# Graph attention on one core: the order of the beginning, first queries, first scores and first values

## The chip, the cores and the metric

One core of a Trainium2 chip runs the whole program. The metric is the device time in microseconds of one execution. The median of three runs of the kernel before is 1126.77 us (1125.39, 1126.77 and 1127.44).

## The reference

For 8 graphs of 1024 nodes with 256 features and 8 heads of 32:

```python
q = (x @ Wq.T + bq)   # k and v likewise, then split into 8 heads
logits = einsum('bhqd,bhkd->bhqk', q, k) / sqrt(DK)
logits = logits + log(clip(adj, ADJ_MIN, None))[:, None, :, :]
attn = softmax(logits, axis=-1)
out = einsum('bhqk,bhkd->bhqd', attn, v)
out = out @ Wo.T + bo
return layer_norm(x + out, gamma, beta)
```

## The kernel before, in words

The work goes in 32 pairs of 128-row query tiles, four pairs (PPB) to a batch. A pair has 16 units, one head and one of the two tiles each, in the order of the table ORDER (heads 0, 4, 3, 5, 2, 1 first). A unit j is one score of 128x1024 on TensorE (L577, two matmuls, two banks of `score` in turn), the logits on VectorE (L875: score plus the logarithm of the adjacency tile, negated, with its row minimum), the exponential on ScalarE (L756), transposes back through TensorE (L606) with copies out on ScalarE and VectorE (L810, L958), and the products with the values (L635). Two heads are turned with VectorE's transpose (L890) and regrouped by 16 DMAs a pair (L341). Scores run AHEAD = 3 units ahead of the unit that is being transposed, exponentials two.

The projections of x to keys, queries and values run on TensorE in float32r halves: every weight and every x is split into a high part (ScalarE, L716 and L724) and a low part (VectorE, L822 and L829), and each output is six matmuls of 128x512 (L515), or twelve of 128x256 for values (L526). ScalarE writes the high part of a key or query (L737), VectorE the low part (L842, semaphore `proj_done`). In the loop, batch b + 1 is projected while batch b is attended to. x comes in two halves of 512 tokens.

Batch 0 has no loop to hide behind, and the code around the change is its beginning. FIRST_ORDER lists (half, output) with outputs 0 and 1 the keys, 2 and 3 the queries; FIRST_VALUES lists the four value outputs. All twelve go one after the other into six banks named `proj`, which the score banks and two of the ring banks alias. Half 0 is in `x_raw`, half 1 in `x_raw1`. Keys go from SBUF to SBUF, four DMAs to a head (`place_keys`, L354, semaphores `k_placed`). Queries go to HBM (`store_first`, L349) and come back regrouped (`load_q_early`, L315: the first four heads, then two more, and `load_q_late`, L320). POOL clips each adjacency tile (L1011), ScalarE takes its logarithm (L750). ADJ_SLOTS = 3 adjacency tiles have a buffer; tile 1 is used from unit 6 on, its logarithm stands ahead of unit 3's work on ScalarE (LOG_STEP).

Every DMA of the program is issued by the SP queue, in the order in which its code stands, and an issue behind a wait waits with it. Each other engine likewise runs its own list in order. So the order of the beginning is written by hand, once per engine: SP (L289 to L394), TensorE (L532 to L559 and L658), ScalarE (L726 to L764) and VectorE (L831 to L881).

Of the kernel before, what the change touches and what calls it, by code (L numbers as in the profile page):

```python
# [10 lines left out]
P = 128  # L11
# [10 lines left out]
HALVES = 2  # L22
TOK = N // HALVES
TT = TOK // P
OUTS = 6

STORES = (0, 2, 4, 5)

FIRST_ORDER = ((0, 0), (1, 0), (0, 2), (0, 1), (1, 1), (0, 3), (1, 2), (1, 3))
FIRST_VALUES = ((0, 4), (0, 5), (1, 4), (1, 5))  # L30


QT = 2
PAIR = QT * P
# [7 lines left out]
AHEAD = 3  # L42
# [4 lines left out]
ADJ_SLOTS = 3  # L47
# [89 lines left out]
def graph_attention(nc, x, xT, adj, wqT, wkT, wvT, woT, bq, bk, bv, bo, gamma, beta, out):  # L137
# [10 lines left out]
    with ExitStack() as ctx:  # L148
# [10 lines left out]
        bv_row = sb("bv_row", [P, D])  # L159
        bo_row = sb("bo_row", [P, D])  # L160
# [47 lines left out]
        ring = [ctx.enter_context(nc.psum_tensor(f"ring{s}", [P, TOK], F32)) for s in range(RING)]  # L208

        attn = ctx.enter_context(nc.psum_tensor("attn", [P, TOK], F32))  # L210

        weights_in = [sem(f"weights_in_{n}") for n in "kqv"]
        biases_in = sem("biases_in")
# [67 lines left out]
        def _(sp):  # L281
            def load_weights(i, w):
                sp.dma_start(w_raw[i][:], w.rearrange("(c p) n -> p c n", p=P)).then_inc(weights_in[i], 16)

            def load_x(raw, b, h):
                sp.dma_start(raw[:], xT.rearrange("b (c p) t -> p b c t", p=P)
                             [:, bass.ds(b, 1), :, h * TOK:(h + 1) * TOK].rearrange("p o c t -> p (o c) t")).then_inc(xT_loaded[h], 16)

            load_weights(0, wkT)  # L289
            load_x(x_raw, 0, 0)  # L290
            load_x(x_raw1, 0, 1)
            load_weights(1, wqT)
            sp.dma_start(bk_col[:], bk).then_inc(biases_in, 16)
            sp.dma_start(bq_col[:], bq).then_inc(biases_in, 16)
            load_weights(2, wvT)
            sp.dma_start(bv_row[:], bv.partition_broadcast(P)).then_inc(biases_in, 16)
            for row, vec in ((bo_row, bo), (gamma_row, gamma), (beta_row, beta)):
                sp.dma_start(row[:], vec.partition_broadcast(P)).then_inc(consts_in, 16)
            sp.dma_start(wo[:], woT.rearrange("(c p) n -> p c n", p=P)).then_inc(consts_in, 16)

            def load_k(heads, b):

# [48 lines left out]
            def place_keys(head):  # L351

                for strip in range(GROUPS):
                    sp.dma_start(k_stack[strip * DK:(strip + 1) * DK, head, :].bitcast(F32),  # L354
                                 k_first[head % QH:P:QH, head // QH, strip // 2, :].bitcast(F32)
                                 ).then_inc(k_placed[head], 16)

            def store_first(n, first, last, sem):

                h, o = FIRST_ORDER[n]  # L360
                sp.wait_ge(proj_done, n + 1)
                store_parts(o, o % DC, slice(h * TOK + first, h * TOK + last),
                            (k_out if o < 2 else q_out)[h][:, o % DC, :, first:last], sem)

            for n in range(QT):
                load_adj(n)

            sp.wait_ge(x_lo_ready, 1)
            load_x(x_raw, 1, 0)
            sp.wait_ge(proj_done, 2)  # L370
            place_keys(0)
            store_first(2, 0, PAIR, first_stored[0])
            sp.wait_ge(proj_done, 5)
            place_keys(4)
            store_first(5, 0, PAIR, first_stored[1])
            sp.wait_ge(first_stored[0], 16 * 2)
            load_q_early(0, 0)
            place_keys(3)
            sp.wait_ge(first_stored[1], 16 * 2)
            load_q_early(0, 1)  # L380
            place_keys(5)
            place_keys(2)
            place_keys(1)
            load_q_late(0)
            place_keys(7)
            place_keys(6)

            store_first(2, PAIR, TOK, queries_stored)
            store_first(5, PAIR, TOK, queries_stored)
            store_first(6, 0, TOK, queries_stored)  # L390
            store_first(7, 0, TOK, queries_stored)
            for n in range(QT, ADJ_SLOTS):
                load_adj(n)
            sp.wait_ge(queries_stored, 16 * 8)  # L394

            def store_projection(g, b, i, n):
# [110 lines left out]
        def _(pe):  # L507
# [23 lines left out]

            first_x = ((x_hi, x_lo), (x_hi1, x_lo1))  # L532
            for n, (h, o) in enumerate(FIRST_ORDER):
                if n < HALVES:
                    pe.wait_ge(x_hi_ready, h + 1)
                    pe.wait_ge(x_lo_ready, h + 1)

                pe.wait_ge(w_hi_ready, o // 2 + 1)
                pe.wait_ge(w_lo_ready, o // 2 + 1)
                if n >= OUTS:  # L540

                    pe.wait_ge(proj_done, n - OUTS + 1)
                channel_projection(proj[:, n % OUTS, :], *first_x[h], o)
            pe.wait_ge(w_hi_ready, 3)
            pe.wait_ge(w_lo_ready, 3)
            for v, (h, o) in enumerate(FIRST_VALUES):
                n = len(FIRST_ORDER) + v

                pe.wait_ge(proj_done, n - OUTS + 1)
                value_projection(proj[:, n % OUTS, :], *first_x[h], o)  # L550


            pe.wait_ge(proj_done, OUTS * HALVES)
            pe.wait_ge(ident_ready, 1)
            pe.wait_ge(consts_in, 16 * 4)

            def scores(g, b, j, first):

                head, t = unit(j)  # L559
# [95 lines left out]
                                          wo[:, quad, :], start=(quad == 0), stop=(quad == QUADS - 1))  # L655
                mm.then_inc(out_proj_ready, 1)

            for j in range(AHEAD):  # L658
                scores(0, 0, j, True)

            def attend(g, b, i, has_prev, has_cur, has_next, projecting):
                first = not has_prev
# [47 lines left out]
        def _(act):  # L710
# [8 lines left out]
            def split_x(raw, b, h):  # L719
                act.wait_ge(xT_loaded[h], 16 * (b + 1))  # L720
                if b > 0:

                    act.wait_ge(proj_ready, OUTS * (HALVES * b + h))
                nc.scalar.activation((x_hi1 if raw is x_raw1 else x_hi)[:], raw[:], ACT.Copy).then_inc(x_hi_ready, 1)  # L724
# [33 lines left out]
                                     accum_out=row_sum[head // QH][g % 2][:, t, head % QH:head % QH + 1]  # L758
                                     ).then_inc(probs_ready, 1)

            split_x(x_raw, 1, 0)
            log_adjacency(0, 0)
            for j in range(EXP_AHEAD):
                exponential(0, j)  # L764

            def copy_inverse(g, quad):
                act.wait_ge(inv_broadcast, QUADS * g + quad + 1)
# [50 lines left out]
        def _(dve):  # L818
# [34 lines left out]
            for n, (h, o) in enumerate(FIRST_ORDER):  # L853
# [1 line left out]
                    split_weights(2)  # L855
                dst = (k_out if o < 2 else q_out)[h][:, o % DC]
                low_part(dst[:, 1, :], dst[:, 0, :], proj[:, n % OUTS, :], n + 1, o)
            for v, (h, o) in enumerate(FIRST_VALUES):
                n = len(FIRST_ORDER) + v
                kt = TT * h + 2 * (o - 4)  # L860
                values_out(v_sb[:, :, kt:kt + 2, :].rearrange("p q s d -> p s q d"), proj[:, n % OUTS, :], n + 1)

            def logits(g, j):

# [6 lines left out]
                if back_g >= 0 and turned(back_j):  # L871
# [4 lines left out]
                                               NEVER, ALU.add, ALU.min,  # L876
                                               neg_max[j % LSLOTS][:]).then_inc(logits_ready, 1)

            split_x(x_raw, 1, 0)
            for j in range(AHEAD):  # L880
                logits(0, j)  # L881

            def turn(g, j):

# [213 lines left out]
```

## Time and profile before

| what | value |
|---|---|
| median of three runs | 1126.77 us |
| the profiled execution | 1127.01 us |
| its span | 1125.2 us |
| TensorE busy | 1092.7 us (97%) |
| VectorE busy | 1024.2 us (91%) |
| ScalarE busy | 1016.2 us (90%) |
| POOL busy | 426.2 us (38%) |
| DMA queue of SP | 272.17 MB, 77.3% of 16 engines |

Times below are microseconds from the start of the span. A row of the timeline shows when an instruction started, how long it took, engine, line and operation, and in brackets the idle time before it on its engine with what ended it. PE is TensorE, PEld its weight loads, DVE VectorE, ACT ScalarE, SPq the DMA issues of the SP queue. Matmuls are pipelined: from the start of one to the start of the next is what it costs, and that is shorter than its own duration.

### The profile page before, as it was taken

To read this page: it belongs to the slowest core of one execution; us is meant where nothing else is said; L and a number is where in the kernel's file an instruction comes from. 1 tells how busy PE (TensorE), PEld (TensorE's weight loads), DVE (VectorE), ACT (ScalarE), POOL (GpSimd) and SP (SyncE) were. 2 spreads that over 40 slices of the span, in tenths; PEclk is the share of its full clock that TensorE was granted. 3 is DMA by queue.
4 is the path that set the end of the run, shared out by engine and by line. 5 is a ranking of instruction groups with operands and counts; after the bars stand their busy time and mean duration, and the time that the engine had idled before them with its cause. 6 is when DMAs were issued, how large, how long until landed. Compare 5 with 4: busy or idle time off the path is not lost. (4 is left out here: it accounts for less than half of the span.)

```text
span 1125.2 us, 25089 instructions
## 1 busy us (share of the span) xinstructions
PE 1092.7 (97%) x9344; PEld 791.2 (70%) x9344; DVE 1024.2 (91%) x1786; ACT 1016.2 (90%) x1812; POOL 426.2 (38%) x355
## 2 busy tenths in 40 slices
PE   6799999999999999999999999999999999999997
PEld 5467777777767677777677777677777777766664
DVE  4789999999999999999999999999999999989995
ACT  3799999999889999999999999999999999889994
POOL 2022244442244432444422444433344441344433
PEclk9899999999999999999999999999999999999999
DMA  8997699777986689876898758996689776975444
GB/s 260 284 288 211 205 303 289 237 236 248 268 300 225 198 272 311 272 232 196 275 340 269 216 194 293 290 298 207 196 310 287 248 225 214 289 227 154 137 125 104
DMA packets 156999, 273.77 MB, mean 243 GB/s; under 512 B 16080, under 2 KB 90320, under 8 KB 156880
## 3 DMA queue, kind: packets, MB, share of 16 engines
q1 hardware_dynamic: 156880, 272.17, 77.3%
q8 instruction: 76, 1.25, 0.4%
q14 instruction: 43, 0.35, 0.1%
HBM read 122.16 MB, written 78.64 MB: 178 GB/s over the span
## 5 line engine op out<-in xcount | busy, mean ns | idle before, releaser
L875 DVE CUSTOM_DVE_ANT_0 neg_logits<-score,adj_log 128x1024 f32<-128x1024 f32 x512 | 617.0, 1211 | 51.9 <-PE score L577 50.6
L756 ACT ACTIVATE neg_logits<-neg_logits,neg_max 128x1024 f32<-128x1024 f32 x512 | 592.7, 1158 | 48.2 <-DVE neg_max L875 43.2
L606 PEld LDWEIGHTS ring<-ident,neg_logits 128*128 128x128 f32 x3072 | 357.8, 140 | 133.4 <-issue 74.3
L606 PE MATMUL ring<-ident,neg_logits 128*128 128x128 f32 x3072 | 450.0, 276 | 1.0 <-ACT probs_T L810 0.9
L810 ACT COPY probs_T<-ring 128x512 f32<-128x512 f32 x576 | 319.0, 584 | 29.3 <-PE ring L606 27.9
L1011 POOL TENSOR_SCALAR adj_log<-adj_log 128x1024 f32<-128x1024 f32 x64 | 177.7, 2777 | 354.3 <-DMA adj_log<-adj 354.3
L577 PE MATMUL score<-k_stack,q_early 128*128 128x512 f32 x768 | 270.1, 434 | 13.7 <-DMA q_early<-q_parts 5.7
L635 PE MATMUL attn<-probs_T,v_sb 128*32 128x256 f32 x4096 | 273.5, 385 | 0.2
L635 PEld LDWEIGHTS attn<-probs_T,v_sb 128*32 128x32 f32 x4096 | 107.5, 109 | 93.0 <-issue 48.8
L890 DVE STREAM_TRANSPOSE turned_probs<-neg_logits 128x1024 f32<-128x1024 f32 x128 | 158.6, 1239 | 3.8 <-DMA probs_T<-turned_probs 3.8
L1045 POOL COPY inv_wide<-inv_sum 128x256 f32<-128x256 f32 x64 | 25.5, 399 | 320.2 <-DVE inv_sum L897 320.2
L958 DVE COPY probs_T<-ring 128x512 f32<-128x512 f32 x192 | 130.9, 682 | 14.2 <-PE ring L606 14.1
L577 PEld LDWEIGHTS score<-k_stack,q_early 128*128 128x128 f32 x768 | 120.2, 192 | 25.4 <-DVE neg_max L875 13.3
L756 ACT ACTIVATION_READ_ACCUMULATOR neg_logits<-neg_logits,neg_max 128x1 f32 x512 | 100.3, 196 | 0.0
L577 PE MATMUL score<-k_stack,q_late 128*128 128x512 f32 x256 | 94.2, 449 | 1.5 <-DVE neg_max L875 1.1
L1032 POOL TENSOR_SCALAR normed<-resid,mean_var,rstd 128x256 f32<-128x256 f32 x62 | 75.8, 1229 | 5.5 <-POOL rstd L1022 5.4
L750 ACT ACTIVATE adj_log<-adj_log 128x1024 f32<-128x1024 f32 x64 | 68.0, 1063 | 0.1
L654 PE MATMUL ring<-wo,attn_T 128*128 128x256 f32 x256 | 62.8, 388 | 0.6 <-DVE attn_T L903 0.6
L654 PEld LDWEIGHTS ring<-wo,attn_T 128*128 128x128 f32 x256 | 45.9, 189 | 16.5 <-issue 11.3
L515 PE MATMUL ring<-x_hi,w_hi 128*128 128x512 f32 x112 | 47.0, 420 | 0.0
L577 PEld LDWEIGHTS score<-k_stack,q_late 128*128 128x128 f32 x256 | 41.0, 191 | 4.7 <-DVE neg_max L875 2.2
L515 PE MATMUL ring<-x_lo,w_hi 128*128 128x512 f32 x112 | 44.2, 394 | 0.0
(62 smaller groups left out, 840.1 us busy)
## 6 DMA issues: line engine op xcount, KB each, us to landing
probs_T<-turned_probs SPq DMA_DIRECT2D x512, 128.0 KB, 3.9
adj_log<-adj SPq DMA_DIRECT2D x64, 512.0 KB, 6.0
k_parts<-proj_out SPq DMA_DIRECT2D x56, 512.0 KB, 5.5
q_parts<-proj_out SPq DMA_DIRECT2D x56, 512.0 KB, 5.4
k_stack<-k_parts SPq DMA_DIRECT2D x28, 1024.0 KB, 7.1
q_early<-q_parts SPq DMA_DIRECT2D x32, 512.0 KB, 5.7
x_raw<-xT SPq DMA_DIRECT2D x16, 512.0 KB, 6.4
q_early<-q_parts SPq DMA_DIRECT2D x32, 256.0 KB, 3.0
```

The source lines that it names most:

```text
L515: mm = nc.tensor.matmul(bank, wp[w][:, c, m * P:(m + 1) * P], xp[:, c, :], start=(s == 0), stop=(s == len(terms) - 1))
L577: mm = nc.tensor.matmul(score[j % 2][:, n * TOK:(n + 1) * TOK], queries[:, t * P:(t + 1) * P], k_stack[:, head, n * TOK:(n + 1) * TOK], st ...
L606: mm = nc.tensor.transpose(bank[:, k * P:(k + 1) * P], neg_logits[j % LSLOTS][:, kt * P:(kt + 1) * P], ident[:])
L635: mm = nc.tensor.matmul(attn[hh * DK:(hh + 1) * DK, 0:PAIR], v_sb[:, quad, kt, hh * DK:(hh + 1) * DK], probs, start=(kt == 0), stop=(kt == ...
L654: mm = nc.tensor.matmul(ring[bank_of(g + 1, ("out", t))][:, 0:D], attn_T[quad][:, t * P:(t + 1) * P], wo[:, quad, :], start=(quad == 0), s ...
L756: nc.scalar.activation(neg_logits[j % LSLOTS][:], neg_logits[j % LSLOTS][:], ACT.Exp, bias=neg_max[j % LSLOTS][:], scale=-1.0, accum_out=r ...
L810: nc.scalar.copy(probs_T[head // QH][:, head % QH, half * HK:(half + 1) * HK, t * P:(t + 1) * P], ring[bank_of(g, use)][:, :].rearrange("p ...
L875: nc.vector.tensor_tensor_reduce(neg_logits[j % LSLOTS][:], score[j % 2][:], adj_log[(QT * g + t) % ADJ_SLOTS][:], -1.0, NEVER, ALU.add, A ...
L890: nc.vector.transpose(turned_probs[:, :, TURNED_HEADS.index(head), :, t, :].rearrange("p g k r -> p k g r"), neg_logits[j % LSLOTS][:].rea ...
L958: nc.vector.tensor_copy(probs_T[head // QH][:, head % QH, half * HK:(half + 1) * HK, t * P:(t + 1) * P], ring[bank_of(g, use)][:, :].rearr ...
L1011: nc.gpsimd.tensor_scalar(tile[:], tile[:], ADJ_MIN, None, ALU.max).then_inc(adj_clipped, 1)
L1032: ins = nc.gpsimd.tensor_scalar(normed[:, t, :], resid[:, t, :], mean_var[:, t, 0:1], rstd[:, 1, t:t + 1], ALU.subtract, ALU.mult)
```

## The change

It touches batch 0's beginning alone. The order of the projections becomes keys, both queries, keys of half 0, and so on. On the SP queue the second half of x moves behind the queries' weights and the three biases; one adjacency tile is loaded at first instead of two; the constants of the end go behind it; the first queries are stored and loaded ahead of most key placements; and the load of batch 1's first x half and of adjacency tile 1 move behind the placements of four heads. On TensorE the values go behind the first scores, into the three ring banks and `attn`: score 0, values 0 and 1, score 1, values 2 and 3, score 2. VectorE follows that order. The split of batch 1's first half moves behind two exponentials on ScalarE and behind three logits on VectorE. No instruction is added or removed.

```diff
-FIRST_ORDER = ((0, 0), (1, 0), (0, 2), (0, 1), (1, 1), (0, 3), (1, 2), (1, 3))
+FIRST_ORDER = ((0, 0), (0, 2), (0, 3), (1, 0), (0, 1), (1, 1), (1, 2), (1, 3))
...
+        first_banks = ring + [attn]
...
             load_x(x_raw, 0, 0)
-            load_x(x_raw1, 0, 1)
             load_weights(1, wqT)
             sp.dma_start(bk_col[:], bk).then_inc(biases_in, 16)
             sp.dma_start(bq_col[:], bq).then_inc(biases_in, 16)
+            sp.dma_start(bv_row[:], bv.partition_broadcast(P)).then_inc(biases_in, 16)
+            load_x(x_raw1, 0, 1)
             load_weights(2, wvT)
-            sp.dma_start(bv_row[:], bv.partition_broadcast(P)).then_inc(biases_in, 16)
...
-            for n in range(QT):
-                load_adj(n)
-
+            load_adj(0)
+            load_constants()
+            store_first(1, 0, PAIR, first_stored[0])
+            store_first(2, 0, PAIR, first_stored[1])
+            sp.wait_ge(proj_done, 4)
+            place_keys(0)
+            sp.wait_ge(first_stored[0], 16 * 2)
+            load_q_early(0, 0)
+            sp.wait_ge(first_stored[1], 16 * 2)
+            load_q_early(0, 1)
+            sp.wait_ge(proj_done, 6)
+            place_keys(4)
+            place_keys(3)
+            place_keys(5)
             sp.wait_ge(x_lo_ready, 1)
             load_x(x_raw, 1, 0)
-            sp.wait_ge(proj_done, 2)
-            place_keys(0)
-            store_first(2, 0, PAIR, first_stored[0])
-            sp.wait_ge(proj_done, 5)
-            place_keys(4)
-            store_first(5, 0, PAIR, first_stored[1])
-            sp.wait_ge(first_stored[0], 16 * 2)
-            load_q_early(0, 0)
-            place_keys(3)
-            sp.wait_ge(first_stored[1], 16 * 2)
-            load_q_early(0, 1)
-            place_keys(5)
+            load_adj(1)
             place_keys(2)
             place_keys(1)
             load_q_late(0)
...
-                if n < HALVES:
+                if h not in [half for half, _ in FIRST_ORDER[:n]]:
                     pe.wait_ge(x_hi_ready, h + 1)
                     pe.wait_ge(x_lo_ready, h + 1)
...
-            for j in range(AHEAD):
-                scores(0, 0, j, True)
+            def first_values(v):
+                if v < 2:
+                    pe.wait_ge(proj_done, 5 + v)
+                value_projection(first_banks[v][:, :], *first_x[FIRST_VALUES[v][0]], FIRST_VALUES[v][1])
+            pe.wait_ge(proj_done, len(FIRST_ORDER))
+            scores(0, 0, 0, True)
+            pe.wait_ge(w_hi_ready, 3)
+            pe.wait_ge(w_lo_ready, 3)
+            first_values(0)
+            first_values(1)
+            scores(0, 0, 1, True)
+            first_values(2)
+            first_values(3)
+            scores(0, 0, 2, True)
...
-            split_x(x_raw, 1, 0)
             log_adjacency(0, 0)
             for j in range(EXP_AHEAD):
                 exponential(0, j)
+            split_x(x_raw, 1, 0)
...
+            logits(0, 0)
+            first_values(0)
+            first_values(1)
+            logits(0, 1)
+            first_values(2)
+            first_values(3)
+            logits(0, 2)
             split_x(x_raw, 1, 0)
-            for j in range(AHEAD):
-                logits(0, j)
```

The stores of the remaining queries follow the new numbers of the outputs, and the third adjacency tile is loaded at the same place as before. The split of half 1 of x still stands ahead of the split of the queries' weights, on ScalarE and on VectorE.

The SP queue, from the first adjacency load on, before:

```order
L329 DMA adj_log<-adj 128x1024 x2
L286 DMA x_raw<-xT 128x2x512
L354 DMA k_stack<-k_first 32x1024 x4
L349 DMA q_parts<-q_out 128x2x256 x2
L354 DMA k_stack<-k_first 32x1024 x4
L349 DMA q_parts<-q_out 128x2x256 x2
L315 DMA q_early<-q_parts 128x4x256
L354 DMA k_stack<-k_first 32x1024 x4
L315 DMA q_early<-q_parts 128x2x256
L354 DMA k_stack<-k_first 32x1024 x12
```

The same queue after the change, from the fourth constant on:

```order
L302 DMA wo<-woT 128x2x256
L352 DMA q_parts<-q_out 128x2x256 x4
L357 DMA k_stack<-k_first 32x1024 x4
L318 DMA q_early<-q_parts 128x4x256
L318 DMA q_early<-q_parts 128x2x256
L357 DMA k_stack<-k_first 32x1024 x12
L287 DMA x_raw<-xT 128x2x512
L332 DMA adj_log<-adj 128x1024
L357 DMA k_stack<-k_first 32x1024 x8
L323 DMA q_late<-q_parts 128x2x256
```

The second q_early load has 4 placements ahead of it instead of 12, and the x load and one adjacency load stand behind 16 instead of ahead of all.

VectorE's list around the first logits (L848 and L855 write values, L829 and L836 the low part of x), before:

```order
L848 TENSOR_TENSOR v_sb<-proj,bv_row 128x2x2x128 x4
L829 TENSOR_TENSOR x_lo<-x_raw,x_hi 128x1024
L875 ISA neg_logits0,neg_max0<-score0,adj_log0 128x1024
L875 ISA neg_max0 128x1
L875 ISA neg_logits1,neg_max1<-score1,adj_log0 128x1024
L875 ISA neg_max1 128x1
L875 ISA neg_logits2,neg_max2<-score0,adj_log0 128x1024
L875 ISA neg_max2 128x1
```

and after:

```order
L882 ISA neg_logits0,neg_max0<-score0,adj_log0 128x1024
L882 ISA neg_max0 128x1
L855 TENSOR_TENSOR v_sb<-ring0,bv_row 128x2x2x128
L855 TENSOR_TENSOR v_sb<-ring1,bv_row 128x2x2x128
L882 ISA neg_logits1,neg_max1<-score1,adj_log0 128x1024
L882 ISA neg_max1 128x1
L855 TENSOR_TENSOR v_sb<-ring2,bv_row 128x2x2x128
L855 TENSOR_TENSOR v_sb<-attn,bv_row 128x2x2x128
L882 ISA neg_logits2,neg_max2<-score0,adj_log0 128x1024
L882 ISA neg_max2 128x1
```

The four value outputs moved from ahead of the three logits to between them, and the split of x from ahead of the first to behind the third.

## Rows read from the trace of the kernel before

**Rows 1.** Busy time by stretch: from:to, length, engines with counts, PEclk, DMA, GB/s.

```profile
31.00:41.00 10.00, 7.24 (x20) 5.16 (x21) 6.17 (x10) 5.08 (x9) 0.00 (x0) 0.50 0.94 227
60.00:100.00 40.00, 40.00 (x354) 29.57 (x353) 36.73 (x63) 36.79 (x66) 7.93 (x6) 1.00 0.78 235
100.00:170.00 70.00, 70.00 (x618) 50.76 (x617) 66.12 (x116) 65.74 (x118) 26.91 (x22) 1.00 0.80 254
```

**Rows 2.** Timeline, SP queue's loads at the start.

```profile
1.22 0.96 SPq L286 DMA_DIRECT2D x_raw<-xT  x2
...
3.88 0.43 SPq L283 DMA_DIRECT2D w_raw<-wvT  x1
...
7.75 1.35 SPq L286 DMA_DIRECT2D x_raw<-xT  x1
```

**Rows 3.** Timeline, split of x half 1 and of the queries' weights.

```profile
7.58 1.06 ACT L724 ACTIVATE x_hi<-x_raw 128x1024 fp32r<-128x1024 f32 x1 [1.17 <-DMA x_raw<-xT]
...
9.82 0.68 DVE L822 SCALAR_TENSOR_TENSOR w_lo<-w_raw,w_hi 128x512 fp32r<-128x512 f32 x1
```

**Rows 4.** Timeline of TensorE, projections and the first scores.

```profile
7.78 0.77 PE L515 MATMUL proj<-x_hi,w_hi 128*128 128x512 f32 x1 [7.78 <-DVE x_lo L829]
...
10.05 0.63 PE L515 MATMUL proj<-x_hi,w_lo 128*128 128x512 f32 x1
...
10.48 0.63 PE L515 MATMUL proj<-x_hi,w_hi 128*128 128x512 f32 x1
...
13.81 0.40 PE L515 MATMUL proj<-x_hi,w_lo 128*128 128x512 f32 x1
...
21.43 0.39 PE L515 MATMUL proj<-x_hi,w_lo 128*128 128x512 f32 x1
...
33.08 2.05 PE L577 MATMUL score<-k_stack,q_early 128*128 128x512 f32 x4 [5.66 <-DMA q_early<-q_parts]
```

**Rows 5.** Timeline of VectorE, low part of the last first projection.

```profile
22.59 0.75 DVE L842 SCALAR_TENSOR_TENSOR q_out<-proj,bqs_col,q_out 128x512 fp32r<-128x512 f32 x1 [0.65 <-ACT q_out L737]
```

**Rows 6.** Timeline of the SP queue from the first placement on.

```profile
14.78 2.47 SPq L354 DMA_DIRECT2D k_stack<-k_first  x4
...
26.73 7.97 SPq L354 DMA_DIRECT2D k_stack<-k_first  x12
...
46.70 1.26 SPq L329 DMA_DIRECT2D adj_log<-adj  x1
51.37 0.37 SPq L286 DMA_DIRECT2D x_raw<-xT  x1
51.78 0.98 SPq L349 DMA_DIRECT2D k_parts<-proj_out  x2
53.85 1.75 SPq L315 DMA_DIRECT2D q_early<-q_parts  x2
...
69.28 0.58 SPq L329 DMA_DIRECT2D adj_log<-adj  x1
```

**Rows 7.** Landing of the four q_early loads up to 62 us.

```profile
DMA to landing us min/median/max: 5.0/6.1/7.9
```

**Rows 8.** Landing of the four x_raw loads up to 62 us.

```profile
DMA to landing us min/median/max: 4.1/5.0/8.9
```

**Rows 9.** Timeline of VectorE, logits 2 and 3 and the loop's first low part.

```profile
37.03 1.23 DVE L875 CUSTOM_DVE_ANT_0 neg_logits<-score,adj_log 128x1024 f32<-128x1024 f32 x1 [0.23 <-PE score L577]
...
38.18 1.22 DVE L875 CUSTOM_DVE_ANT_0 neg_logits<-score,adj_log 128x1024 f32<-128x1024 f32 x1
...
43.04 0.75 DVE L842 SCALAR_TENSOR_TENSOR proj_out<-ring,bk_col,proj_out 128x512 fp32r<-128x512 f32 x1 [1.06 <-ACT proj_out L737]
```

**Rows 10.** Timeline, clip of adjacency tile 3 on POOL and its logarithm on ScalarE.

```profile
73.95 2.77 POOL L1011 TENSOR_SCALAR adj_log<-adj_log 128x1024 f32<-128x1024 f32 x1 [10.57 <-DMA adj_log<-adj]
...
77.66 1.06 ACT L750 ACTIVATE adj_log<-adj_log 128x1024 f32<-128x1024 f32 x1
```

More of the change, by code:

```diff
@@ L294, in _, with load_constants @@
             sp.dma_start(bq_col[:], bq).then_inc(biases_in, 16)
+            sp.dma_start(bv_row[:], bv.partition_broadcast(P)).then_inc(biases_in, 16)
+            load_x(x_raw1, 0, 1)
             load_weights(2, wvT)
-            sp.dma_start(bv_row[:], bv.partition_broadcast(P)).then_inc(biases_in, 16)
-            for row, vec in ((bo_row, bo), (gamma_row, gamma), (beta_row, beta)):
-                sp.dma_start(row[:], vec.partition_broadcast(P)).then_inc(consts_in, 16)
-            sp.dma_start(wo[:], woT.rearrange("(c p) n -> p c n", p=P)).then_inc(consts_in, 16)
+            def load_constants():
+                for row, vec in ((bo_row, bo), (gamma_row, gamma), (beta_row, beta)):
+                    sp.dma_start(row[:], vec.partition_broadcast(P)).then_inc(consts_in, 16)
+                sp.dma_start(wo[:], woT.rearrange("(c p) n -> p c n", p=P)).then_inc(consts_in, 16)
             def load_k(heads, b):
@@ L386, in _ @@
             place_keys(6)
+            store_first(1, PAIR, TOK, queries_stored)
             store_first(2, PAIR, TOK, queries_stored)
-            store_first(5, PAIR, TOK, queries_stored)
             store_first(6, 0, TOK, queries_stored)
             store_first(7, 0, TOK, queries_stored)
-            for n in range(QT, ADJ_SLOTS):
-                load_adj(n)
+            load_adj(2)
             sp.wait_ge(queries_stored, 16 * 8)
@@ L543, in _ @@
                 channel_projection(proj[:, n % OUTS, :], *first_x[h], o)
[L544 to L555, printed above, removed]
             def scores(g, b, j, first):
@@ L656, in output_projection @@
                 mm.then_inc(out_proj_ready, 1)
-            for j in range(AHEAD):
-                scores(0, 0, j, True)
+            def first_values(v):
[12 more added lines that the diff above has]
+            scores(0, 0, 2, True)
+            pe.wait_ge(ident_ready, 1)
+            pe.wait_ge(consts_in, 16 * 4)
+            pe.wait_ge(proj_done, OUTS * HALVES)
             def attend(g, b, i, has_prev, has_cur, has_next, projecting):
@@ L857, in _, with first_values @@
                 low_part(dst[:, 1, :], dst[:, 0, :], proj[:, n % OUTS, :], n + 1, o)
-            for v, (h, o) in enumerate(FIRST_VALUES):
-                n = len(FIRST_ORDER) + v
+            def first_values(v):
+                h, o = FIRST_VALUES[v]
                 kt = TT * h + 2 * (o - 4)
-                values_out(v_sb[:, :, kt:kt + 2, :].rearrange("p q s d -> p s q d"), proj[:, n % OUTS, :], n + 1)
+                values_out(v_sb[:, :, kt:kt + 2, :].rearrange("p q s d -> p s q d"), first_banks[v][:, :], len(FIRST_ORDER) + v + 1)
             def logits(g, j):
```

## The prediction, made before the change was timed

> **What bounds the kernel now.** I read the busy time by stretch first. After 60 us TensorE is booked for the whole stretch, and VectorE and ScalarE for over nine tenths of it [rows 1]; nothing there is touched, so what the change does to the time is the microseconds by which the pipeline enters that state sooner or later, if no later queue takes them back. Second, the timeline of the beginning. Three things are to be seen. (a) The first score starts at 33.08, after 5.66 us in which TensorE waited for q_early [rows 4]. (b) The SP queue issues without a pause worth naming from 14.78 to 47.96, and then, but for 3.4 of waiting for stored queries and 1.1 for a score, to 69.28 [rows 6]. (c) TensorE's clock: six matmuls of a projection are 0.43 us apart at 10.05 and 10.48, which is the level of 1.2 GHz; from 13.81 to 21.43 33 steps take 7.62, 0.23 each, the level of 2.4 [rows 4]; from 31 to 41 us, after that idle time, the granted clock is 0.50, the lower level [rows 1].
>
> **The change, step by step** (times in us from the span's start).
>
> *Second half of x later.* x_raw1 was the second of two loads at 1.22; now the weights of the queries, two biases and bv_row go ahead, and it is issued where w_raw of the values was, at 3.9 [rows 2]. That is 2.2 later. ScalarE waited 1.17 for this load [rows 3]. Its landing moves by something between nothing and 2.2; I take 1.6, near the upper end, since 385 KB now go ahead of it. ScalarE and VectorE still split this half before they split the weights of the queries, so w_lo of the queries ends not at 10.50 [rows 3] but at 12.1. Before, the second projection used the keys' weights and could start at 10.48 [rows 4]; now it is a query and waits until 12.1. Cost: 1.6.
>
> *Projections.* The clock rose by 13.8, 6 us after the first matmul at 7.78, with no break between [rows 4]. Now the run breaks at 10.7. Bounds: it rises as before, at 13.8, or 6 us after 12.1, at 18.1. I take 17.3, nearer to the second: after the restart at 33.08, with breaks in it, it was low until 41 [rows 1, 4]. So projections two and three run at 6 x 0.43 = 2.6 each and end at 14.7 and 17.3; the other five take 6 x 0.23 = 1.4 each and end at 24.2. Before, the last ended at 21.7 [rows 4].
>
> *Queries to HBM and back.* From the start of a projection's last matmul to the end of its low part are 21.43 to 23.34, 1.9 [rows 4, 5]. The third is done at 16.9 + 1.9 = 18.8, the fourth at 18.5 + 1.9 = 20.4. The SP queue stores both queries by 20.0, places the keys of head 0 (4 issues, 2.5 [rows 6]) from 20.4 to 22.9, and issues the two q_early loads at 22.9 and 23.5, end 24.1. The stores of this size, issued ahead of the key placements as before, are not last. The landing of the loads lies between 5.0 and 7.9, median 6.1 [rows 7]: 29.6. Gain: the first score starts 3.5 sooner.
>
> *Values behind scores.* Before, 48 value matmuls followed the projections' last one of 21.43 and ended by 27.4 (33.08 less its 5.66), inside the wait for q_early, at no cost [rows 4]. That cover is gone: TensorE is idle from 24.2 to 29.6, and 24 of them stand between scores 0 and 1, 24 between 1 and 2. The idle time is 5.4, against 5.66 before, so I take it that the clock falls again. Back after 6 us of unbroken work (bounds: not fallen at all, or 8 us as before): 35.6. Values 0 and 1 take 24 x 0.215 = 5.2, half of the 0.43 for half the columns; values 2 and 3 take 24 x 0.115 = 2.8. Score 0 29.6 to 30.5, values to 35.7, score 1 36.2, values to 38.9, score 2 39.4. VectorE's logits start some 0.4 behind a score at the high clock, so logits 2 run from 39.8 to 41.0; before they began at 37.03 and logits 3 at 38.18 [rows 9].
>
> *Split of the next x.* x_raw of batch 1 was loaded at 7.75 [rows 2] and split in VectorE's idle time ahead of logits 0, at no cost. Now it is loaded behind 12 key placements, at 24.1 + 8.0 = 32.1 [rows 6], and split between logits 2 and 3. It adds 1.23 to VectorE's path: logits 3 start at 42.2 instead of 38.18, 4.0 late. Its landing lies between 4.1 and 8.9, median 5.0 [rows 8]; with 6 it is there at 38.1, ScalarE has it split by 40.1, and it hides.
>
> *What is won back.* VectorE idled 1.1 before the loop's first low part at 43.04 [rows 9], since that projection ran at the low clock; the clock is up by then, so 4.0 becomes 2.9. VectorE is also idle for 3.3 of 60 to 100 [rows 1]; of such pauses I count 1.5 as won back, the softest term (between none and 2.9). Sum: +1.4.
>
> *A second chain says the same.* The SP queue gets two loads more to issue after 24 us and starts later: the placements of heads 2 and 1 end at 24.1 + 8.0 + 1.0 + 5.3 = 38.4 instead of 34.7 [rows 6], 3.7 later, so the x load at 51.37, which waits for the stored queries, moves to 55.1. Between the end of the key stores at 52.8 and the q_early issue at 53.85 the queue waited 1.1 for a score; 2.6 remain. From there it issues until 69.28 without a pause [rows 6]; that adjacency load moves to 71.9, its clip from 73.95 + 2.77 = 76.7 to 79.3, and ScalarE's logarithm began at 77.66, 0.9 after it [rows 10]. So ScalarE is held by 2.6 - 0.9 = 1.7 whatever the early gain, 0.3 beyond the sum and within its error. A gain larger than this allows can't pass.
>
> Here a rule speaks against the change. The page "DMA: Bandwidth & Descriptors" of the Trainium skill, section "Rules for kernel authors", says to issue a DMA early, compute, and wait for it late. The x load of 7.75 stood so, 25 us ahead of the first score [rows 2, 4], and the second adjacency tile too; both are now issued close to their use. By that rule the landing of x would show in full, the first rival below; by the sum above it hides behind the values.
>
> The profiled execution took 1127.01; +1.4 gives 1128.4. It stands 0.24 above the median of 1126.77, which is what is compared, so **1128.2**.
>
> **Rivals.** *One, slower: the x load holds both engines.* If it lands 8 or more after its issue it decides. At 8.9, its longest, it is there at 41.0, is split on ScalarE by 42.1 and on VectorE by 43.4, 1.2 behind the sum; the first projection of the loop waits for the same tile, and with the low clock lasting 8 us instead of 6 another 1.0 comes on top. That gives 1129.4 to 1130.4, and with the SP queue's landings longer by as much 1131.5. For it: 12 placements go ahead, and q_early needed up to 7.9. Against: the median of 5.0 [rows 7, 8]. Chance of more than 0.2% slower: 0.33. *Two, faster: the clock is up.* It rises at 13.8 in spite of the break and does not fall in the wait; then the last projection ends at 22.6, q_early lands at 27, and logits 3 start at 36.5 to 37, some 1.5 sooner than before, 2.5 with what is won back. The SP chain leaves none or 0.3 of it; with placements at 0.62 each as at 14.78 rather than 0.66 as at 26.73 [rows 6], 28 of them give 1.2 more: 1125.3. Only with shorter landings as well does it pass 0.2%, near 1124.3. Chance of that: 0.10. *Three, nothing shows:* the steps cancel within a microsecond, 1126 to 1127.5; 0.17.
>
> **Numbers.** 0.2% is 2.25 us, about what a measurement of this kernel can tell from no change. Forecast (0 to 2.25 late, beyond case three) 0.40, case three 0.17, together 0.57 for the same; slower 0.33, faster 0.10. The range reaches into both rivals: 1124.9 to 1131.5.
>
> **What would show it.** ScalarE's second x_hi starts near 9.1, the second projection near 12.1 behind w_lo; q_early's last load is issued near 23.5; the first score starts near 29.6, then two packs of 24 value matmuls, the first at 0.2 us a step; x_lo runs between logits 2 and 3; logits 3 start near 42; the adjacency load of 69.28 stands near 71.9. It is wrong if the second projection starts at once behind the first, if the values run at 0.115, or if logits 3 start before 38.2; then the time should fall.

## The result and the profile after

The change made the kernel slower: 1130.51 us, median of 9 runs, against 1126.06, median of 9 runs of the kernel before. The ratio is 1.0039 with a 95% interval of 1.0028 to 1.0051. The profiled execution took 1131.08 us, its span is 1129.3. Line numbers after the change are other ones: L875 became L882, L577 L566, L842 L849, L354 L357.

Where the time went is told by one instruction at several places. ScalarE takes the logarithm of an adjacency tile before unit 3's work of every pair, and splits x once in a while. In the kernel before and after the change the logarithms start at 44.50 and 48.67, 65.18 and 69.22, 77.66 and 82.09, and a later split of x at 164.61 and 168.66. So 4.2 us are lost before 49 us, and 4.0 to 4.4 are found at each later place. Timeline of ScalarE after the change:

```profile
37.37 1.06 ACT L731 ACTIVATE x_hi<-x_raw 128x1024 fp32r<-128x1024 f32 x1 [1.79 <-DMA x_raw<-xT]
...
46.11 0.69 ACT L744 ACTIVATE proj_out<-ring,bk_col 128x512 fp32r<-128x512 f32 x1 [4.01 <-PE ring L517]
...
48.67 1.07 ACT L757 ACTIVATE adj_log<-adj_log 128x1024 f32<-128x1024 f32 x1
...
82.09 1.06 ACT L757 ACTIVATE adj_log<-adj_log 128x1024 f32<-128x1024 f32 x1
...
168.66 1.05 ACT L731 ACTIVATE x_hi<-x_raw 128x1024 fp32r<-128x1024 f32 x1
```

ScalarE waited 4.01 us for the loop's first projection. The timeline of TensorE shows why:

```profile
11.76 0.77 PE L517 MATMUL proj<-x_hi,w_hi 128*128 128x512 f32 x1 [1.13 <-DVE w_lo L829]
...
16.92 0.39 PE L517 MATMUL proj<-x_hi,w_hi 128*128 128x512 f32 x1
...
23.67 0.40 PE L517 MATMUL proj<-x_hi,w_lo 128*128 128x512 f32 x1
27.55 1.19 PE L566 MATMUL score<-k_stack,q_early 128*128 128x512 f32 x2 [3.49 <-DMA q_early<-q_parts]
28.54 0.41 PE L528 MATMUL ring<-w_hi,x_hi 128*128 128x256 f32 x1
...
30.46 0.29 PE L528 MATMUL ring<-w_hi,x_hi 128*128 128x256 f32 x1
...
36.66 0.70 PE L566 MATMUL score<-k_stack,q_early 128*128 128x512 f32 x2 [0.47 <-issue]
37.20 1.03 PE L595 MATMUL ring<-ident,neg_logits 128*128 128x128 f32 x8
42.30 1.22 PE L566 MATMUL score<-k_stack,q_early 128*128 128x512 f32 x2 [4.06 <-DMA k_stack<-k_first]
43.31 0.63 PE L517 MATMUL ring<-x_hi,w_hi 128*128 128x512 f32 x1
```

The first score starts 5.5 us sooner than at 33.08 [rows 4], and at 36.66, its fourth score, TensorE is 2.8 us ahead of the kernel before (39.50). Then the fifth score (unit 4, head 2) waits 4.06 us for the keys of head 2. Behind that wait stand the loop's first projection and the transposes, and TensorE's clock falls: a granted clock of 0.50 in 41 to 47, and matmuls of 0.63. Two rows of busy time by stretch after the change, and a third for 10 to 20 us, columns as in [rows 1]:

```profile
27.00:31.00 4.00, 3.45 (x16) 3.29 (x17) 1.23 (x2) 0.84 (x1) 0.00 (x0) 0.57 1.05 208
41.00:47.00 6.00, 4.71 (x12) 3.63 (x13) 2.38 (x4) 1.99 (x4) 1.80 (x1) 0.50 1.05 243
10.00:20.00 10.00, 8.87 (x28) 6.60 (x27) 5.29 (x8) 3.63 (x7) 2.78 (x1) 1.00 0.38 124
```

The last row is the other half of the story. From 10 to 20 us the DMA engines are now busy for 0.38 of the time, at 124 GB/s. The clock's column reads 1.00 in it, but the steps of 0.43 us between the projections' matmuls up to 16.6 are those of the lower level: in this stretch the level is read from the steps. The same stretch in the kernel before:

```profile
10.00:20.00 10.00, 10.00 (x37) 8.01 (x36) 5.44 (x9) 4.66 (x7) 5.52 (x2) 1.00 0.85 282
```

The 1 MB of the x and adjacency loads left that empty stretch for one in which the engines are busy for 1.03 to 1.05. The timeline of the SP queue after the change (start, duration of the issues):

```profile
16.19 3.30 SPq L352 DMA_DIRECT2D q_parts<-q_out  x4
20.02 2.47 SPq L357 DMA_DIRECT2D k_stack<-k_first  x4
22.53 1.26 SPq L318 DMA_DIRECT2D q_early<-q_parts  x2
23.83 7.51 SPq L357 DMA_DIRECT2D k_stack<-k_first  x12
31.39 0.58 SPq L287 DMA_DIRECT2D x_raw<-xT  x1
32.01 0.51 SPq L332 DMA_DIRECT2D adj_log<-adj  x1
32.57 5.89 SPq L357 DMA_DIRECT2D k_stack<-k_first  x8
...
56.42 0.37 SPq L287 DMA_DIRECT2D x_raw<-xT  x1
...
73.69 0.58 SPq L332 DMA_DIRECT2D adj_log<-adj  x1
```

The keys of head 2 are the first four of the eight at 32.57. In the kernel before they stood second of the three heads issued from 26.73 on, so from about 29.4 [rows 6]. The four landed 5.9 us after their issue in the median, where those of 29.3 to 31.9 took 3.7 before. The row of the DMA view after the change, 32.5 to 35.4 us, whose columns are KB each and the median us from issue to landing:

```profile
k_stack<-k_first SPq DMA_DIRECT2D x4, 128.0 KB, 5.9
```

The x load at 56.42, which waits until the stored queries have landed, and the adjacency load at 73.69 stood at 51.37 and 69.28 [rows 6]. The timeline of VectorE after the change begins:

```profile
36.37 1.21 DVE L882 CUSTOM_DVE_ANT_0 neg_logits<-score,adj_log 128x1024 f32<-128x1024 f32 x1
...
38.46 1.23 DVE L836 TENSOR_TENSOR x_lo<-x_raw,x_hi 128x1024 fp32r<-128x1024 f32 x1 [0.87 <-ACT x_hi L731]
39.60 1.22 DVE L882 CUSTOM_DVE_ANT_0 neg_logits<-score,adj_log 128x1024 f32<-128x1024 f32 x1
...
43.55 1.22 DVE L882 CUSTOM_DVE_ANT_0 neg_logits<-score,adj_log 128x1024 f32<-128x1024 f32 x1 [1.57 <-PE score L566]
...
46.83 0.75 DVE L849 SCALAR_TENSOR_TENSOR proj_out<-ring,bk_col,proj_out 128x512 fp32r<-128x512 f32 x1 [2.05 <-ACT proj_out L744]
```

Logits 2 are 0.7 sooner than before, logits 3 are 1.4 later (38.18 [rows 9]) because of the split between them, and the loop's first low part is 3.8 later (43.04).

### The profile page after: what moved, and what is told of

It reads as the page before. It is cut to its first block and busy times, and to the rows that moved or that the text cites. A ratio compares the mean times of both kernels' runs of the same rounds, so it can differ in the third digit from the quotient of the medians.

```text
span 1129.3 us, 25089 instructions
## 1 busy us (share of the span) xinstructions
PE 1095.8 (97%) x9344; PEld 793.2 (70%) x9344; DVE 1023.6 (91%) x1786; ACT 1016.4 (90%) x1812; POOL 426.1 (38%) x355
## 5 line engine op out<-in xcount | busy, mean ns | idle before, releaser
L882 DVE CUSTOM_DVE_ANT_0 neg_logits<-score,adj_log 128x1024 f32<-128x1024 f32 x512 | 616.6, 1210 | 53.0 <-PE score L566 51.6
L566 PE MATMUL score<-k_stack,q_early 128*128 128x512 f32 x768 | 269.4, 433 | 14.4 <-DMA k_stack<-k_first 4.1
L566 PEld LDWEIGHTS score<-k_stack,q_early 128*128 128x128 f32 x768 | 119.8, 191 | 25.5 <-DVE neg_max L882 11.8
L566 PE MATMUL score<-k_stack,q_late 128*128 128x512 f32 x256 | 94.2, 449 | 1.5 <-DVE neg_max L882 1.1
L566 PEld LDWEIGHTS score<-k_stack,q_late 128*128 128x128 f32 x256 | 41.0, 191 | 4.7 <-DVE neg_max L882 2.2
```

Source lines behind the costliest of these rows:

```text
L566: mm = nc.tensor.matmul(score[j % 2][:, n * TOK:(n + 1) * TOK], queries[:, t * P:(t + 1) * P], k_stack[:, head, n * TOK:(n + 1) * TOK], st ...
L882: nc.vector.tensor_tensor_reduce(neg_logits[j % LSLOTS][:], score[j % 2][:], adj_log[(QT * g + t) % ADJ_SLOTS][:], -1.0, NEVER, ALU.add, A ...
```

## The experiments

Three theories stood at first. **K**: the keys of head 2 come late, since two 512 KB loads and their issues stand ahead of them. **V**: the values between the scores cost it. **S**: the late start does, with x half 1 behind the biases and still split ahead of the queries' weights. Each kernel was timed in alternation with the kernel before; the ratios are to it. In the diffs `-` is the change; in that of kernel 8 it is the kernel before. Kernels 1 to 4, 5 to 8 and 9 to 12 ran on three chips, on which the kernel before had medians of 1125.49, 1126.06 and 1125.81. A ratio takes all the runs and is not exactly the quotient of two medians.

**1. Both loads early again.**

```diff
             load_adj(0)
             load_constants()
+            load_adj(1)
+            sp.wait_ge(x_lo_ready, 1)
+            load_x(x_raw, 1, 0)
...
             place_keys(5)
-            sp.wait_ge(x_lo_ready, 1)
-            load_x(x_raw, 1, 0)
-            load_adj(1)
             place_keys(2)
```

> The change, with the x load of batch 1 and adjacency tile 1 issued early again, behind the constants. Theory K (the keys of head 2 arrive late, because two 512 KB loads and their two issues stand ahead of them; unit 4's score waits 4.06 us for them at 42.30 and the clock falls there): the wait of unit 4's score for k_stack shrinks from 4.06 to under 1 us, the score starts at 38 to 39, the clock stays up, and the time falls by 4 to 5 us against the change, to 1125 to 1126.5. Theory V (the values between the first scores cost it): no change, 1130 to 1131. Theory S (the late second half of x and the lost clock at the start cost it): no change, 1130 to 1131.

1128.20 us, ratio 1.0021 (1.0010 to 1.0032). Unit 4's score starts at 38.70 and waits for nothing, the clock stays up, and the logarithm that stood at 48.67 is at 44.49, where it was before the change. So the wait and its 4.2 us are gone. But only about half shows in the time, 1128.20 where theory K had 1125 to 1126.5. The 4.2 us come back by 45 and 2 are lost again at 75: VectorE's turn waits for the regroup DMAs. Its timeline:

```profile
75.63 1.25 DVE L902 STREAM_TRANSPOSE turned_probs<-neg_logits 128x1024 f32<-128x1024 f32 x1 [2.16 <-DMA probs_T<-turned_probs]
```

This points to a second limit behind the first, the SP queue's.

**2. The queries' weights split ahead of x half 1,** on ScalarE and on VectorE.

```diff
             split_x(x_raw, 0, 0)
-            split_x(x_raw1, 0, 1)
             split_weights(1)
+            split_x(x_raw1, 0, 1)
```

> The change, with the queries' weights split ahead of the second half of x on ScalarE and VectorE. The second projection then starts near 10.5 instead of 11.76. Theory S: the clock rises at 13.6 instead of 16.8, the projections end 2 us sooner, and the whole 3 to 4 us come back: 1126.5 to 1127.5. Theory K: the queries go out 1 to 2 us sooner, and with them all key placements, so unit 4's score starts 1 to 2 us sooner: 1128.5 to 1129.5. Theory V: 1 us or less.

1129.75 us, ratio 1.0033 (1.0022 to 1.0044), which can't be told from the change. The profile did what was expected: no gap between the first and the second projection, the clock up at 14, the first score at 25.42. But in the timeline of TensorE unit 4's score still waits, now until 40.81:

```profile
40.81 0.82 PE L566 MATMUL score<-k_stack,q_early 128*128 128x512 f32 x2 [3.52 <-DMA k_stack<-k_first]
```

The score starts 1.5 us sooner than in the change, and nothing of that is seen in the time. S alone fails.

**3. The values ahead of score 0 again,** on TensorE and VectorE, still in the ring banks.

```diff
+            first_values(0)
+            first_values(1)
+            first_values(2)
+            first_values(3)
             pe.wait_ge(proj_done, len(FIRST_ORDER))
             scores(0, 0, 0, True)
-            first_values(0)
-            first_values(1)
             scores(0, 0, 1, True)
-            first_values(2)
-            first_values(3)
             scores(0, 0, 2, True)
```

> The change, with the four value projections ahead of score 0 again, still into the ring banks. Theory V: logits 1 and 2 start 2 to 3 us sooner, and 2 to 3 us come back: 1127.5 to 1128.5. Theory K: score 0 starts 1.5 to 2 us later, scores 1 and 2 sooner, but unit 4's score still waits for the keys of head 2 until about 42.3: no change within 0.7 us, 1130 to 1131. Theory S: no change.

1130.50 us, ratio 1.0035 (1.0023 to 1.0046). Scores 1 and 2 wait 1.03 and 1.96 us for their own keys, and unit 4's for 2.14. V falls: with the values moved away, scores 1 and 2 wait for keys, so between the scores the values stand in time that would be spent waiting.

**4. Edits 1 and 2 together.**

> Both edits of the first two kernels: early loads and the queries' weights first. Theory K: no wait for keys above 1 us, and the start 1 to 2 us sooner; the SP queue then limits: 1124 to 1125.5, as fast as the kernel before or 1 to 2 us faster. Theory V: 1129 to 1131. Theory S: 1126.5 to 1127.5, no better than with the weights first alone.

1125.82 us, ratio 0.9993 (0.9983 to 1.0003): the whole loss is undone, with values, stores and scores in the change's order. Kernels 2 and 4 differ by the two loads alone and ran on one chip: 1129.75 and 1125.82, 3.9 us, with intervals far apart. This is the cleanest measure of what the late loads cost. At 63.14 the logarithm of the next pair is 2.0 us ahead of the kernel before (65.18), at 77.25 only 0.4: VectorE's turn waits 1.2 us for the regroup, and ScalarE 0.17 for a clip on POOL. Timeline of ScalarE of this kernel:

```profile
77.25 1.06 ACT L757 ACTIVATE adj_log<-adj_log 128x1024 f32<-128x1024 f32 x1 [0.17 <-POOL adj_log L1023]
```

Hence theory **Q**: two limits stand close behind each other, the compute engines' (keys of head 2, clock) and the SP queue's, whose order of loads, stores and regroups has to get through before the second pair can go on. The next three test it.

**5. Edit 4, and the queue's wait for the stored queries moved** from ahead of the x load and key stores of the first pair to ahead of its q_early loads.

```diff
-            sp.wait_ge(queries_stored, 16 * 8)
...
+                    if g == 0:
+                        sp.wait_ge(queries_stored, 16 * 8)
                     sp.wait_ge(scores_ready, UNITS * g + 12)
                     load_q_early(g + 1, 1)
```

> Early loads and the queries' weights first, and the SP queue's wait for the stored queries moved from ahead of the x load and the key stores of the first pair to ahead of its q_early loads. Theory Q (two limits: with the keys in time the compute engines are 2.0 us ahead of the kernel before at 63 us, and the SP queue's regroup and adjacency loads of the first pair take all but 0.4 back): the regroup starts 1 to 1.5 us sooner than 56.15, VectorE's wait for it (1.2 us) goes, and the time is 1 to 1.5 us below that without this edit, 1124 to 1125 where the kernel before takes 1125.5. Rival L (the landing of the stored queries, at 51.97, holds the q_early loads just as well, since they now wait for it): 0.3 us or less, 1125.5 to 1126.

1125.29 us beside 1126.06, ratio 0.9989 (0.9979 to 0.9999). The regroup starts at 53.99 instead of 56.15, 2.2 sooner, but its last twelve issues now take 10.64 us instead of 9.62, and the adjacency load behind them is only 0.9 sooner, at 68.95. VectorE's wait shrinks to 1.0. The gain on kernel 4, some 0.4 us by the ratios, lies within both intervals and between what Q (1 to 1.5 us) and rival L (0.3 or less) had, so it does not decide between them.

**6. The kernel before with that wait moved.**

> The kernel before with that one wait moved. Its q_early loads at 53.85 waited for a score, not for the queue. Both theories: no change within 0.5 us. If it is faster by over 1 us, the SP queue limited the kernel before as well, and the slack of 0.9 us read at the logarithm was no slack.

1125.84 us, ratio 1.0001 (0.9989 to 1.0013). Its profiled execution has no wait of VectorE for the regroup, and the clip ends 0.3 us ahead of the logarithm (0.9 in the kernel before). Its adjacency load is 2.5 us sooner (66.74) and its time is the same, so the queue did not limit the kernel before.

**7. The change with that wait moved.**

> The change with that one wait moved, the keys of head 2 still late. Theory Q: the compute engines are 4.1 us late at 48 us by themselves and the SP queue's chain ends within 0.3 us of them, so freeing the queue alone gives nothing or at most 0.5 us: 1130 to 1131. If the queue's chain alone made the loss, 1.5 us or more come back: 1129 or less.

1130.23 us, ratio 1.0044 (1.0029 to 1.0058): nothing back. Unit 4's score waits 4.14 us for its keys. In its profiled execution the clock was up when the second projection started at 12.61 (0.23 a step) and did not fall ahead of the first scores; the wait for keys was there all the same, so the clock is not its cause.

**8. The kernel before with the two loads late,** and nothing else of the change.

```diff
-            for n in range(QT):
-                load_adj(n)
-
-            sp.wait_ge(x_lo_ready, 1)
-            load_x(x_raw, 1, 0)
+            load_adj(0)
...
             place_keys(5)
+            sp.wait_ge(x_lo_ready, 1)
+            load_x(x_raw, 1, 0)
+            load_adj(1)
             place_keys(2)
```

> The kernel before with one part of the change alone: the x load of batch 1 and adjacency tile 1 moved behind the placement of four heads. Theory K: the keys of head 2 land late here too, unit 4's score waits 1 us or more for k_stack where it waited for none, the split of x waits as well, and the stored queries land 2 to 3 us later than 51.37, so that this part alone costs 2.5 to 4 us: 1128 to 1129.5. Theory V or S (the cost lies in the new order of the projections and values): within 1 us of 1125.5.

1129.55 us, ratio 1.0033 (1.0020 to 1.0045). This one part makes nearly the whole loss of 1.0039 by itself. The way is partly another: here the split of x stands ahead of logits 0 on both engines, so ScalarE and VectorE stand still until x is there. Timeline of ScalarE of this kernel:

```profile
34.84 1.06 ACT L723 ACTIVATE x_hi<-x_raw 128x1024 fp32r<-128x1024 f32 x1 [12.46 <-DMA x_raw<-xT]
```

TensorE then waits 3.77 us for logits 0 ahead of its third score, and unit 4's score does not wait for keys, against what was expected. The stored queries land late as well: the x load behind them is at 54.37, 3.0 later than in the kernel before (51.37) and 2.0 sooner than in the change (56.42).

**9 and 10. One of the two loads early,** the adjacency tile or x. For the tile:

```diff
             load_constants()
+            load_adj(1)
...
             load_x(x_raw, 1, 0)
-            load_adj(1)
```

And for x:

```diff
             load_constants()
+            sp.wait_ge(x_lo_ready, 1)
+            load_x(x_raw, 1, 0)
...
             place_keys(5)
-            sp.wait_ge(x_lo_ready, 1)
-            load_x(x_raw, 1, 0)
             load_adj(1)
```

> The change with adjacency tile 1 alone loaded early again; the x load stays behind four heads' keys. Theory K (bytes and issues ahead of the keys of head 2 and of the stored queries count, 512 KB each): unit 4's score waits about half of 4.06, and about half of the 0.2% comes back that both loads early gave: 1129 to 1129.8. Rival A (x alone does it, since its late landing also holds the split): under 0.5 us comes back.

> The change with the x load of batch 1 alone early again; adjacency tile 1 stays late. Theory K: as with the tile alone, half: 1129 to 1129.8. Rival A: x alone gives back all that both gave, 1128.2.

1130.55 us, ratio 1.0037 (1.0024 to 1.0050), and 1128.90 us, ratio 1.0031 (1.0019 to 1.0043). The intervals overlap each other's and those of the change and of edit 1, so neither the half nor the whole is shown for either load; theory K had 1129 to 1129.8 for both, and the tile's median lies above that, x's just below. The profiles show the parts: with the tile early unit 4's score waits 1.77 us for its keys, with x early 3.52; in both VectorE then waits for the regroup, 2.13 and 1.04, and the pair's adjacency load is at 73.26 and 73.15, hardly sooner than 73.69.

**11. The keys of head 2 ahead of the two late loads.**

```diff
+            place_keys(2)
             sp.wait_ge(x_lo_ready, 1)
             load_x(x_raw, 1, 0)
             load_adj(1)
-            place_keys(2)
```

> The change with the keys of head 2 placed ahead of the x and adjacency loads, which stay late. Theory K with theory Q: the wait of unit 4's score for keys goes (under 0.5 us), but x lands 2.5 us later, so the split and logits 3 move from 38.46 and 39.60 to 41 and 42; and the stored queries land as late as in the change, near 56. So at most 1 us comes back: 1129.5 to 1130.5. If the wait of the score for keys were the whole loss, 3 to 4 us would come back: 1127.

1131.21 us, ratio 1.0048 (1.0034 to 1.0061): nothing back at all. Unit 4's score starts at 39.18 with no wait for keys. x is there 2.2 us later instead, and the loop's first projection waits for its low part. The timeline of TensorE:

```profile
42.03 0.47 PE L517 MATMUL ring<-x_hi,w_hi 128*128 128x512 f32 x1 [2.14 <-DVE x_lo L836]
```

So the logarithm of 48.67 comes back by 1.7 us only, to 46.96, still 2.5 behind the kernel before, and at 82.10 ScalarE waits for the clip. Timeline of ScalarE:

```profile
39.57 1.06 ACT L731 ACTIVATE x_hi<-x_raw 128x1024 fp32r<-128x1024 f32 x1 [2.81 <-DMA x_raw<-xT]
...
46.96 1.06 ACT L757 ACTIVATE adj_log<-adj_log 128x1024 f32<-128x1024 f32 x1
...
82.10 1.06 ACT L757 ACTIVATE adj_log<-adj_log 128x1024 f32<-128x1024 f32 x1 [1.01 <-POOL adj_log L1023]
```

How far the clip was behind in the change, the timeline of POOL after the change shows:

```profile
79.01 2.77 POOL L1023 TENSOR_SCALAR adj_log<-adj_log 128x1024 f32<-128x1024 f32 x1 [11.57 <-DMA adj_log<-adj]
```

It ended at 81.78, and the logarithm stood at 82.09 without a wait. K alone fails too. In the change the wait of 4.06 us is what ends last; with it gone, the wait for x keeps 2.5 of the 4.2 us, and the SP queue's chain, which stood 0.3 us behind, brings the logarithm to 82.10, against 82.09 in the change.

**12. The best kernel, edit 5, with the values ahead of score 0.**

> The best kernel so far (loads early, weights first, wait moved) with the values ahead of score 0 again. If the order of the values is of no account in it, as the landing of the keys and then the SP queue's chain set the pace: within 0.7 us of 1125.3. If values between the scores were the good part of the change, it is 1 us or more slower.

1124.44 us beside 1125.81, ratio 0.9987 (0.9976 to 0.9997). It is faster than the kernel before by about 1.4 us, and not told apart from kernel 5. Here as well no cost or gain of the values' place is shown within the intervals.

The two columns in the middle are from the profiled executions, the adjacency load behind the first pair's regroup and the logarithm that needs it:

| kernel | load issued | logarithm | ratio to before |
|---|---|---|---|
| before | 69.28 | 77.66 | 1 |
| best, values first (12) | 67.94 | 76.00 | 0.9987 |
| early, weights, wait (5) | 68.95 | 76.59 | 0.9989 |
| early, weights (4) | 69.83 | 77.25 | 0.9993 |
| before, wait moved (6) | 66.74 | 75.03 | 1.0001 |
| loads early (1) | 71.94 | 79.65 | 1.0021 |
| x early (10) | 73.15 | 80.72 | 1.0031 |
| weights first (2) | 73.21 | 80.93 | 1.0033 |
| before, loads late (8) | 72.54 | 80.36 | 1.0033 |
| values first (3) | 74.32 | 81.72 | 1.0035 |
| tile early (9) | 73.26 | 81.51 | 1.0037 |
| the change | 73.69 | 82.09 | 1.0039 |
| change, wait moved (7) | 71.08 | 78.76 | 1.0044 |
| keys of head 2 first (11) | 74.53 | 82.10 | 1.0048 |

But for 6 and 7 the order of the logarithm is nearly that of the times: 8 stands up to 0.6 us too early, 3 by 0.2 too late, and over the whole table 6.1 us of the column go with 0.0061 of the ratio, 6.9 us. The load's column follows less closely; that of the kernel before is sooner than kernel 4's. 6 and 7 are the two in which the queue was freed alone, and in both the one profiled execution was the fastest or nearly so of its kernel (1123.67 with a median of 1125.84, 1128.44 with 1130.23). Against the spans of the same executions they are no exceptions: from the logarithm to the end of the span are 1046.9 and 1047.8 us in them, 1045.2 to 1048.7 in all fourteen.

How much one execution's beginning can differ from another's, kernel 6 shows. Up to the moved wait its lists are those of the kernel before, yet TensorE's steps became short at 10.58 instead of near 13.7, and its first score started at 30.88, 2.2 us sooner than at 33.08. Its timeline of TensorE:

```profile
10.58 0.39 PE L516 MATMUL proj<-x_lo,w_hi 128*128 128x512 f32 x1
```

So a time read in one profiled execution can be off by as much as the effects looked for; the ratios, over all runs, can't be replaced by it.

## Why the prediction was half right

The range held the time and the second chain was the right place to look, but the forecast, 1128.2 and most likely no difference, was too low by 2.3 us. That the range reached far enough is partly luck: its upper part was made for rival one, a wait for x, with a chance of 0.33, and the time came there by another wait. By its steps:

- *Second half of x later:* 1.6 forecast, 1.3 measured: w_lo of the queries ran at 10.93, the second projection started at 11.76, with the clock not up until 16.9 as chosen (17.3).
- *Queries to HBM and back:* the first score at 29.6, measured 27.55. The mis-sized term is the landing of q_early: 3.9 and 4.3 us, below the 5.0 that was taken as its lower end. They were issued with the DMA engines busy for 0.67 of the time (22 to 24 us), where the first of the kernel before was issued at 0.94. The moved 1 MB is not the reason: with both loads early, in kernel 1, they took 3.8 and 4.1.
- *Values behind scores:* the clock fell in the wait as forecast, but was back at 30.5, 3 us after the restart and not 6. Logits 2 were at 36.37, not 39.8.
- *Split of the next x:* x was split on ScalarE 6.0 us after its issue (6 taken), and VectorE waited 0.87 us for it. Logits 3 were 1.4 late, not 4.0.
- *What was left out:* which keys stand behind the two moved loads. The text counted their 1.0 us of issue in the SP chain, but not that unit 4's score needs the keys of head 2 at 38.2. That is the step that failed. Those keys were 3.7 us from issue to landing before and 5.9 after, they were issued some 3 us later, and the score waited until 42.30, with the clock down behind it. That is also why the 1.1 us did not come that a high clock in the loop's first projection was to give: it ran at 0.50. The place was in reach: the queue's order says which head stands where, and TensorE's that unit 4 is head 2.
- *What is won back:* 1.5 was taken, named the softest term. Nothing was: 4.1 late on VectorE at 47.75, 4.1 on ScalarE at 168.66. VectorE's pauses in 60 to 100 are, in the kernel before, waits for scores (1.9), transposes (1.2) and a projection (0.4), so they can move along with the engines that end them; its busy time in that stretch did not rise after the change (36.73 before, 36.31 after).
- *The second chain:* right in each link, and undersized. The x load behind the stored queries was forecast at 55.1 and came at 56.42, the adjacency load at 71.9 and 73.69. Two terms were too small. The stored queries' landing was left as it was, but from the end of their issue to the x load were 4.7 us before, 6.0 after, and 4.8 in kernel 1, with the 1 MB out of the way. And the 1.1 us of waiting for a score that were to absorb a delay did so only until the q_early loads themselves, whose issue took 2.61 instead of 1.75; the regroup started 4.9 late (60.56, before 55.64). The clip behind the adjacency load was 5.1 late, 79.01 instead of 73.95. Less 0.9 of slack, the queue alone bounds the loss at 4.1, about the whole of it.
- *Rival one* had the result and the sign by a wait for x of 8.9 us. In the change x was 6.0 from issue to use, and logits 3 were only 1.4 late. Its mechanism is seen in kernel 11, where x is issued behind the keys of head 2: ScalarE waits for it 2.81 us, TensorE 2.14 for its low part.
- *The rule of the Trainium skill* ("DMA: Bandwidth & Descriptors", "Rules for kernel authors") is to issue a DMA early and to wait for it late. The runs agree with it here: kernels 2 and 4, which differ by the place of the two loads, stand at ratios of 1.0033 and 0.9993.

What stays open: how the remaining 0.2% of kernel 1 divides between the late start of the queue (its first store at 16.69 instead of a placement at 14.78) and the clock; kernel 4 mends both at once. That the two limits close behind each other made the whole loss of the change is argued from kernels 7 and 11, which take away one each and give nothing back. The change with both taken away, head 2 first and the wait moved, was not run, and by the wait for x in kernel 11 it would not give all back.

## What to carry to other kernels

A load that has no user for 20 us was harmless here where the queue was empty; issued ahead of keys and stores in a full queue, two of them cost 3.9 us (kernels 4 and 2). So before such a load is moved, list for every issue behind it when its user needs it, and ask that of both the next wait and the queue's last one. Where one wait seems to make the whole loss, look how far behind it the next chain stands before expecting the time back; here it was 0.3 us. Pauses that repeat in every unit gave none of the delay back here.

## What the runs showed of the hardware

The time from issue to landing depended on what went ahead. Key placements of 128 KB took 3.7 us in the median when issued between 29.3 and 31.9 in the kernel before, and 5.9 behind 1 MB more, between 32.5 and 35.4 after the change. Kernels 4 and 2, which differ by the place of that 1 MB alone, show the same between 29 and 35: 3.5 and 5.9. The 512 KB of q_early took 5.5 when issued at 22.80 in the kernel before, with the DMA engines busy for 0.94 of 22 to 24 us, and 3.9 at 22.53 in the change, with 0.67.

TensorE's clock rose at quite different times after similar starts: 6 us after the first matmul at 7.78 in the kernel before, 3 us after 7.46 in kernel 6, whose list is the same up to there, and 9 us after 7.73 in the change, with one gap of 1.13 us between. After the wait for q_early it was 3 us after 27.55 in the change, with values behind the score, and 8 us after 33.08 in the kernel before. The runs don't show what decides it.

The eight kernels with nine or more runs spread over 3 to 6 us, and the 95% intervals of their ratios reach 0.1% to either side, so that many runs just resolve a difference of one or two microseconds.
